# Graph attention in a long kernel: the first attention's sixteen heads in one run, both attentions' TensorE code written out

**Trace summary.** One profiled execution on the slowest core, in us unless ns is written; L12 is line 12 of the kernel. 1 busy time (PEld: TensorE's weight loads), 2 busy tenths in 40 slices (PEclk: granted clock), 3 DMA queues, 4 the chain that ended last, 5 costly groups with the idle time before them and its releaser, 6 DMA issues. The chain is left out here.

```text
span 3709.0 us, 70477 instructions
## 1 busy us (share of the span) xinstructions
PE 3227.3 (87%) x28000; PEld 2212.4 (60%) x28000; DVE 2408.0 (65%) x3584; ACT 1475.1 (40%) x2072; POOL 435.3 (12%) x570
## 2 busy tenths in 40 slices
PE   8789988989968899988689995658999979899999
PEld 5579967974437444436546662337888857544444
DVE  6529945974449877508999995459999833233333
ACT  4538836965541333214232210127667533111111
POOL 1010000001117010104412121220000000000000
PEclk9899999999989999999899997789999989999999
DMA  7124101123345000004512320631111041212110
GB/s 265 56 90 168 34 26 49 45 84 126 113 144 170 12 23 18 17 30 141 182 37 94 128 72 22 246 139 31 41 32 38 9 150 55 79 44 78 60 59 31
DMA packets 168820, 300.08 MB, mean 81 GB/s; under 512 B 66376, under 2 KB 95944, under 8 KB 161352
## 3 DMA queue, kind: packets, MB, share of 16 engines
q1 hardware_dynamic: 141904, 210.08, 17.2%
q0 software_dynamic: 26768, 88.10, 6.2%
HBM read 200.42 MB, written 96.67 MB: 80 GB/s over the span
## 5 line engine op out<-in xcount | busy, mean ns | idle before, releaser
L1572 PE MATMUL o<-Xa,WT 128*128 128x512 f32 x1024 | 446.8, 594 | 0.0
L946 PE MATMUL acc<-R,above 128*128 x2048 | 401.3, 250 | 27.4 <-DVE under L898 27.4
L700 PE MATMUL acc<-R,M 128*128 x12288 | 396.2, 194 | 20.8 <-DVE M L650 17.5
L700 PEld LDWEIGHTS acc<-R,M 128*128 128x128 bf16 x12288 | 386.3, 98 | 33.9 <-issue 29.1
L1596 PE MATMUL zps<-XW,edges 128*128 128x256 bf16 x3072 | 348.2, 277 | 47.5 <-DMA edges<-tiles_dram 19.0
L1729 DVE SCALAR_TENSOR_TENSOR below<-E,th 128x2048 bf16<-128x2048 f32 x160 | 386.7, 2472 | 1.4
L716 ACT ACTIVATE M<-arow,fac 128x2048 bf16<-128x2048 f32 x192 | 365.4, 2000 | 10.5 <-DMA arow<-arow_dram 10.5
L1596 PEld LDWEIGHTS zps<-XW,edges 128*128 128x128 bf16 x3072 | 304.8, 100 | 94.0 <-issue 47.8
L1572 PEld LDWEIGHTS o<-Xa,WT 128*128 128x128 f32 x1024 | 193.8, 191 | 240.7 <-issue 240.7
L650 DVE TENSOR_TENSOR M<-M,adjT 128x2048 bf16<-128x2048 bf16 x192 | 223.8, 1219 | 154.5 <-ACT M L716 152.5
L841 ACT ACTIVATE above<-arow,fac 128x1024 bf16<-128x1024 f32 x256 | 276.3, 1138 | 96.9 <-PE acc L946 96.5
(11 more groups left out here) (352 smaller groups left out, 5199.2 us busy)
## 6 DMA issues: line engine op xcount, KB each, us to landing
edges<-tiles_dram SPq DMA_DIRECT2D x64, 512.0 KB, 3.8
arow<-arow_dram SPq DMA_DIRECT2D x24, 1024.0 KB, 4.9
raw<-in_adj SPq DMA_DIRECT2D x16, 1024.0 KB, 5.1
a<-in_adj SPq DMA_DIRECT2D x16, 1024.0 KB, 6.7
XW<-parts SPq DMA_DIRECT2D x16, 768.0 KB, 8.3
x<-in_x SPq DMA_DIRECT2D x32, 256.0 KB, 5.2
seq_dram<-seq POOLq DMA_DIRECT2D x32, 256.0 KB, 3.4
tiles_dram<-adjT POOLq DMA_DIRECT2D x16, 512.0 KB, 9.1
```

Source lines behind the costliest of these rows:

```text
L700: ins = nc.tensor.matmul(acc[t // per][:, t % per].rearrange("p v w -> p (v w)"), M[m][:, t * P:(t + 1) * P], R[:, bass.ds(j, 1), p, cols( ...
L946: ins = nc.tensor.matmul(acc[k][:, side].rearrange("p q w -> p (q w)"), mask, rows.rearrange("p h q w -> p (h q w)"), start=(j == 0 and n ...
L1572: ins = nc.tensor.matmul(o[:], WT[u % 2][:, j, :], Xa[:, j, :], start=(j == 0), stop=(j == NT - 1))
```

**Starting point.**

| | before |
|---|---|
| median of three | 3708.45 us (3706.44 to 3712.17) |
| profiled execution, its own time | 3711.03 us |
| its span | 3709.0 us |
| TensorE busy | 3227.3 us, 87% |
| VectorE busy | 2408.0 us, 65% |
| ScalarE busy | 1475.1 us, 40% |
| mean granted TensorE clock | 0.943 |
| instructions | 70477 |

**Computes.**

```python
# layer 0: H = 16 heads of DH = 32
seq = (x @ W_seq).reshape(N, H, DH)
scores = score1[:, :, None] + score2[:, None, :]      # score = seq . a1, seq . a2
scores = leaky_relu(scores, 0.2) + (1.0 - adj)[None] * MASK_VAL
hidden = einsum('hij,jhd->ihd', softmax(scores, axis=-1), seq)
# layer 2: NHEADS = 8 of NHID = 64
e = leaky_relu(e_src[:, :, None] + e_dst[:, None, :], 0.2)
e = where(adj[None] > 0, e, NEG)
h = einsum('hnm,hmd->hnd', softmax(e, axis=-1), Wh)
```

**Change tried.** heads_attend now runs once over all sixteen heads, with features split for four heads at a time (HG = 4): the first four before the heads, those of the next four within the heads before, four tiles a head, in steps at masks 9, 12 and 15 on VectorE and at 12 and 14 on ScalarE. The third part is written to R by VectorE itself. The sums over all edges are made for each head by itself (all_edges), the three parts side by side in one product of 99 columns, and added up by VectorE. The ring has nine masks; the zero products that opened and closed the sums are gone but for one a head. The stores of the turned adjacency start with the stage. In both attentions TensorE's loops are written out. In the second one, the first round's masks are made between the splits of the first group. A line of "..." stands for lines left out (helpers for loads, casts and splits are those of the second attention with the names of the first, and the allocation of small buffers).

```diff
-def heads_attend(pr, c, fac, seq_dram, arow_dram, hid_dram, H, DH, g, HG, keep=None):
+def heads_attend(pr, c, fac, seq_dram, arow_dram, hid_dram, H, DH, keep):
     nc = pr.nc
     adjT = c["adjT"]
     W = DH + 1
+    HG = 4
+    GROUPS = H // HG
     CG = HG * DH
...
+    PER, PER_ALL = 7, 4
+    BANKS, BANKS_ALL = -(-NT // PER), NT // PER_ALL
+    NM = 9
+    BY_ACT = [j for j in range(NT) if j % 4 != 3]
+    raws_upto = [sum(b <= j for b in BY_ACT) for j in range(NT)]
     with pr.stage():
...
+        R = pr.sb("R", [P, 2 * HG, NT, PARTS, 2, W], BF16)
+        rest = [pr.sb(f"rest{b}", [P, HG, 2, W]) for b in range(4)]
+        seq = [pr.sb(f"seq{b}", [P, HG, DH]) for b in range(4)]
...
+        acc = [pr.ps(f"acc{k}", [P, PER, 2, W]) for k in range(BANKS)]
+        acc_all = [pr.ps(f"acc_all{k}", [P, PER_ALL, PARTS, W]) for k in range(BANKS_ALL)]
...
         block = pr.block()
...
+        def next_tiles(h):
+            g = h // HG + 1
+            return [(g, 4 * (h % HG) + v) for v in range(4)] if g < GROUPS else []
+        @block.gpsimd
+        def _(pool):
+            keep(pool)
         @block.sync
         def _(sp):
...
+        @block.scalar
+        def _(act):
...
+            act.sem_inc(sums_read, BANKS)
+            for four in range(NT // 4):
+                for p in range(2):
+                    for b in range(4):
+                        cast(0, 4 * four + b, p)
+            for h in range(H):
+                act.wait_ge(a_loaded[h % 2], 16 * (h // 2) + 16)
+                for j in range(NT):
+                    if j in BY_ACT:
+                        raw(h, j)
+                    if j == 5 and h:
+                        copy_sums(h - 1)
+                    if j == 12 or j == 14:
+                        for g, t in next_tiles(h):
+                            cast(g, t, (j - 12) // 2)
+            copy_sums(H - 1)
         @block.vector
         def _(dve):
...
+            def mask(h, j):
+                if j in BY_ACT:
+                    dve.wait_ge(raw_done, len(BY_ACT) * h + raws_upto[j])
+                    ins = nc.vector.tensor_tensor(M[(NT * h + j) % NM][:], M[(NT * h + j) % NM][:], adjT[:, j, :], ALU.min)
+                else:
+                    n = NT * h + j
+                    if n >= NM:
+                        dve.wait_ge(mask_used, n - NM + 1)
+                    ins = nc.vector.scalar_tensor_tensor(out=M[(NT * h + j) % NM][:], in0=arow[h % 2][:], scalar=fac[:, 4, j, h:h + 1],
+                                                         in1=adjT[:, j, :], op0=ALU.is_gt, op1=ALU.mult)
+                ins.then_inc(mask_done, 1)
+            def sums_of_all(h):
+                for k in range(BANKS_ALL):
+                    dve.wait_ge(all_done, BANKS_ALL * h + k + 1)
+                    nc.vector.tensor_reduce(T[:, k * PER_ALL:(k + 1) * PER_ALL], acc_all[k][:].rearrange("p t q w -> p t w q"),
+                                            AX.X, ALU.add).then_inc(all_read, 1)
             def mix(h):
...
+            dve.sem_inc(all_read, BANKS_ALL)
+            for four in range(NT // 4):
+                for step in (weigh, take_high, take_middle):
+                    for b in range(4):
+                        step(0, 4 * four + b)
+            for h in range(H):
+                dve.wait_ge(a_loaded[h % 2], 16 * (h // 2) + 16)
+                for j in range(NT):
+                    if j == 8 and h:
+                        mix(h - 1)
+                    if j == 10:
+                        sums_of_all(h)
+                    mask(h, j)
+                    step = {9: weigh, 12: take_high, 15: take_middle}.get(j)
+                    if step:
+                        for g, t in next_tiles(h):
+                            step(g, t)
+            mix(H - 1)
         @block.tensor
         def _(pe):
...
+            def all_edges(h):
+                g, slot = h // HG, h % (2 * HG)
+                for j in range(NT):
+                    pe.wait_ge(rest_done[j % 4], 4 * (4 * g + j // 4) + 4)
+                    for t in range(NT):
+                        k = t // PER_ALL
+                        if j == 0 and t % PER_ALL == 0:
+                            pe.wait_ge(all_read, BANKS_ALL * h + k + 1)
+                        ins = nc.tensor.matmul(acc_all[k][:, t % PER_ALL], adjT[:, j, cols(t, P)],
+                                               R[:, slot, j, :, 1, :],
+                                               start=(j == 0 and t % PER_ALL == 0), stop=(j == NT - 1 and t % PER_ALL == PER_ALL - 1),
+                                               skip_group_check=True)
+                        if j == NT - 1 and t % PER_ALL == PER_ALL - 1:
+                            ins.then_inc(all_done, 1)
+            def masked(h):
+                slot = h % (2 * HG)
+                for j in range(NT):
+                    pe.wait_ge(mask_done, NT * h + j + 1)
+                    for t in range(NT):
+                        k = t // PER
+                        last = t % PER == PER - 1 or t == NT - 1
+                        if j == 0 and t % PER == 0:
+                            pe.wait_ge(sums_read, BANKS * h + k + 1)
+                        for p in range(PARTS):
+                            ins = nc.tensor.matmul(acc[k][:, t % PER].rearrange("p v w -> p (v w)"), M[(NT * h + j) % NM][:, cols(t, P)],
+                                                   R[:, slot, j, p].rearrange("p v w -> p (v w)"),
+                                                   start=(j == 0 and t % PER == 0 and p == 0),
+                                                   stop=(j == NT - 1 and last and p == PARTS - 1), skip_group_check=True)
+                        if j == NT - 1 and last and t < NT - 1:
+                            ins.then_inc(sums_done, 1)
+                    ins.then_inc(mask_used, 1)
+                nc.tensor.matmul(acc[BANKS - 1][:, 0, 0, 0:1], c["zero16"][:, 0:P], c["zero16"][:, 0:1],
+                                 start=False, stop=True, skip_group_check=True).then_inc(sums_done, 1)
+            for h in range(H):
+                all_edges(h)
+                masked(h)
...
 def heads_attend_halves(pr, c, fac, seq_dram, arow_dram, hid_dram, H, DH):
@@ -841,21 +832,22 @@
                     nc.scalar.activation(above[jp % NB][:, v, :], arow[h % 2][:, half * NH:(half + 1) * NH], ACT.Relu,
                                          bias=fac[:, 5, 2 * jp + v, h:h + 1], scale=STEEP).then_inc(raw_done, 1)
+            act.wait_ge(a_loaded[0], 16)
             for four in range(NT // 4):
+                raws(0, 2 * four)
                 for p in range(2):
                     for b in range(4):
                         cast(0, 4 * four + b, p)
-            act.wait_ge(a_loaded[0], 16)
-            for jp in range(2):
-                raws(0, jp)
-            for j in ONE_TILES:
-                negative(0, j)
+                raws(0, 2 * four + 1)
+                for b in range(4):
+                    if 4 * four + b in ONE_TILES:
+                        negative(0, 4 * four + b)
             for r in range(ROUNDS):
                 act.wait_ge(a_loaded[r // HALVES % 2], 16 * (r // HALVES // 2) + 16)
                 first, second = next_tiles(r)
                 casts = {4: [(t, 0) for t in first], 5: [(t, 1) for t in first] + [(t, 0) for t in second], 6: [(t, 1) for t in second]}
                 for jp in range(PAIRS):
-                    if r or jp >= 2:
+                    if r:
                         raws(r, jp)
                     for (g, t), p in casts.get(jp, ()):
                         cast(g, t, p)
@@ -919,12 +911,15 @@
                 for step in (weigh, take_high, take_middle):
                     for b in range(4):
                         step(0, 4 * four + b)
+                for v in range(2):
+                    masks(0, 2 * four + v)
             for r in range(ROUNDS):
                 first, second = next_tiles(r)
                 steps = {3: [(weigh, t) for t in first], 4: [(take_high, t) for t in first] + [(weigh, t) for t in second],
                          5: [(take_middle, t) for t in first] + [(take_high, t) for t in second], 6: [(take_middle, t) for t in second]}
                 for jp in range(PAIRS):
-                    masks(r, jp)
+                    if r:
+                        masks(r, jp)
                     if jp == LEAD - 1 and r:
                         end(r - 1)
                     for step, (g, t) in steps.get(jp, ()):
@@ -943,29 +938,29 @@
                 else:
                     sides.append((under[m][:, v, cols(k, P)], 1, R[:, slot, j, 1]))
                 for n, (mask, side, rows) in enumerate(sides):
-                    ins = nc.tensor.matmul(acc[k][:, side].rearrange("p q w -> p (q w)"), mask, rows.rearrange("p h q w -> p (h q w)"),
+                    ins = nc.tensor.matmul(acc[k][:, side].rearrange("p q w -> p (q w)"), mask, rows.rearrange("p q w -> p (q w)"),
```

(192 more changed lines are left out.)

42 lines of the change are left out of this document (2 added, 40 removed).

**Estimate beforehand.** The prediction took TensorE to bound both attentions, with VectorE close behind in the second. From 3708 us it took 48 off for the first attention and 8 for the second, giving 3652 us, range 3628 to 3685.

**After the run.** The edit saved 1.6% of the run time.

The changed kernel takes 3652.86 us (median of four, 3649.7 to 3654.01) against 3710.31 us for the kernel before on the same chip: ratio 0.9842, 95% interval 0.983 to 0.9854. Its profiled span is 3647.9 us.

What follows compares the result with a forecast made beforehand.

Steps and rivals of the forecast that it cites:

- TensorE sets the time of both attentions, VectorE close behind in the second: Where the change acts, TensorE was taken as the limit in both attentions, with VectorE nearly level in the second only.
- The costs of a head: First attention, after the change: TensorE needs 36.5 us per head, from (396.2 + 187)/16; VectorE needs 36 at most.
- the 45 ns of an all-edge product of 99 columns: First attention: 4,096 such products at about 45 ns each, 187 us in all, the same as before.
- The zero products at about 15 us opening and as much closing: First attention: removing these products from TensorE saves 14.7 us for the opening ones and about as many for the closing.
- The second start, 26 us gained, against 25 lost in the first head: First attention: dropping the second stage start saves some 26 us; the first head, unable to overlap, costs some 25 more.
- Net 48 us: First attention: all savings less the first head's loss and competing adjacency stores were put at about 48 us off.
- Nine mask buffers "must just hide it": First attention: nine buffers must just hide VectorE's work, 36 us a head at most, behind 11.7 us of all-edge products.
- 8 us from the second attention: Second attention: masks made during the split start TensorE earlier, where it waited 39.0 us for the first; 8 us off.
- The strongest other way: Masked products: written-out instructions fetched too slowly, 8 ns more per pair over 12,288, ending near 3750 us; slower given 0.11.

**Why the time was right and its parts were not.**

The change made the kernel 57 us faster, 1.6%, as forecast (3652 us against 3652.86 measured). That the figure agrees to within 1 us is luck: its two parts were both off. The main cause of the gain is that VectorE's masks are now made under TensorE's products over all edges, so that work taken off TensorE in the first attention counts. Before, the kernel first made the sums over all edges for eight heads, 96 us in which TensorE was full and VectorE busy for 28, and then went through the heads, in which VectorE was busy 206.4 of 214 us and TensorE 209. After, each head has its own all-edge products; VectorE makes masks ahead under them, and TensorE runs at 533.6 of 535 us.

Three runs show it. With TensorE's code changed alone (loops written out, flags in place of zero products, the two stages kept) the kernel took 3708.31 us against 3710.8 before: a head still took 26.6 us with VectorE at 97%, and the masked products' waits for masks within the heads rose from 1.9 to 14.6 us. With some 9 us of a head's mask work taken off VectorE in that arrangement the head fell to 24.2 us, about the 24.1 that the masked part of a head takes in the changed kernel. With the zero products put back into the changed kernel it took 3669.16 us, still 41.6 under the kernel before. So with the same kind of TensorE code the two arrangements stand at 3708.31 and 3652.86 us. Of the new arrangement's parts (one stage in place of two, sums over all edges by head, nine mask buffers, features split for four heads at a time) none was run alone.

From first product to last the stage went from 660.8 us to 601.7. The two traces divide it so: the masked part of sixteen heads from 26.85 to 24.1 us each, 44 us, which is in size TensorE's own zero products, their waits and the loops; the sums over all edges from 194 to 188 us, 6; and the pauses around starts from 37.1 us (10.6, 16.1 and 10.4) to 28.2 (the first head's 64.0 less a steady 35.8), 9.

Point by point:

- "TensorE sets the time of both attentions, VectorE close behind in the second": this step failed. In the first one's heads VectorE was level with TensorE, and its wait rows hid it, since each wait was short: in 594 to 808 us TensorE waited 8.9 us for masks, 7.0 of them the first. The stretch's busy time (206.4 of 214) was what told it. In the changed kernel the step holds for the first attention: TensorE sets the time there.
- The costs of a head, 36.5 us of TensorE from 24.8 and 11.7: right, 35.8 measured (24.1 and 11.7); so was the 45 ns of an all-edge product of 99 columns, 46 ns measured (11.7 us for 256). In all the 4,096 took 197.0 us and not 187, since those of the first head took 18.7, in 147 to 180 us, where the granted clock was 0.66.
- The zero products at about 15 us opening and as much closing: put back into the changed kernel they cost 16.3 us in all, their bare duration. In the old arrangement they took 2.1 us a head, 33 in all, half of it waits for the copies of the sums; but taken out there with the loops, they gave 2.5. So the price forecast, 30 us, was what they took and not what taking them out gave.
- The second start, 26 us gained, against 25 lost in the first head: about right, 26.5 us of pauses gone (16.1 before the sums over all edges and 10.4 before the first mask), and the first head 28.2 us over a steady one. But the old first start had pauses of its own, 10.6 us, which the sum forgot.
- "Net 48 us" for the first attention: the terms named, 30 of zero products and 26 of the start less 25, make some 31, so the sum did not follow from its terms. Measured were 61. What was not named were the pauses of the first start (10.6 us), the 6 us of the sums over all edges, and the loops and the waits for sum copies and masks within the heads.
- Nine mask buffers "must just hide it": they did; after the first head the masked products had no wait for another engine. How many fewer would do wasn't tried, so that nine are needed isn't shown.
- 8 us from the second attention: failed. Put back as it was, it left the kernel at 3651.33 us, no difference. TensorE began 12.9 us earlier there and gave all of it back in two rounds, waiting for VectorE. After the change TensorE waits 2.1 to 2.7 us for it once in each of the first twelve rounds of sixteen.
- The strongest other way, a written-out stream that is fetched too slowly: the mechanism is real, its form and size were off. It came as pauses of 0.7 to 3.1 us, 5.4 us in all, in the first head, and 1.4 us in the rest, and not as a price on each product: a masked product with its weight load took 31.4 ns (24.1 us for 768) where 32 had been read from the kernel before. The 8 ns of that outcome are an assumption that no run shows. Whether the changed kernel would be faster with its loops kept wasn't run. In the old arrangement with nothing but the loops written out the pauses came to 12.2 us, and the kernel took 3720.93 us, 10 more than before.

So the first attention gave 61 us in place of 48 and the second nothing in place of 8: two errors of opposite sign, and the total hid them.

**What to carry to other kernels.**

Where two phases of one stage are bound by different engines, put a piece of each side by side, with a ring of buffers between them so that the one can work ahead of the other. Here cutting instructions of the engine that looked busiest gave 2.5 us of 3710 while another was at 96% in the same stretch. Read the busy time of every engine by stretch before naming the limit, as waits in a balanced pipeline can be too short to show (1.9 us in 214 here). Make the terms of a sum add up to it before trusting it.

**What the runs showed of the hardware that was not expected.**

Written-out code paused TensorE for long only while the DMA engines were nearly full. With the loops written out and nothing else changed, TensorE stood still 12.2 us in seven pauses of 0.5 to 3.3 us between 264 and 317 us, while the stores of the adjacency ran (DMA busy share 0.86); when these stores were moved to the later heads the pauses moved there (14.4 us in eight between 604 and 660 us, share 0.80), and 264 to 317 us had none at a share of 0.17. The looped kernel, with the stores in 264 to 317 us too (0.82), had one pause of 1.4 us. With DMA mostly idle (0.15), the changed kernel's written-out heads ran with 1.4 us of pauses in some 500. The long ones come after 128 products or a multiple, and 128 are 256 instructions with the weight loads, and the queue of kind "instruction" moved 0.28 MB in 17 packets in 137 to 320 us, 16 KB each, against 4 packets in the looped kernel:

```profile
q8 instruction: 17, 0.28, 0.6%
```

```profile
q8 instruction: 4, 0.07, 0.1%
```

The Trainium skill, "Runtime: NRT & Kernel Launch", section "Instruction fetch mechanics", says that code comes in blocks of 16 KiB, 256 instructions, over a DMA queue of the engine's own, mostly hidden. The packets and the spacing of the pauses agree; here it was hidden almost wholly with the DMA engines free, and not with them at 0.80 to 0.86. The same section has a taken branch cost a fetch where its target lies outside the code at hand, and prefers full unrolling where possible. In this stage the loops fetched little (the 4 packets), and for it the measurement decides otherwise: written out, the unchanged arrangement was slower, by a ratio of 1.0029 (1.0017 to 1.004).
